# Setup of a masked-attention and experts kernel: mask read as words and first, semaphores raised inside the setup, output weights split during the attention's first turns

## Chip, cores and metric

The kernel runs on one core of one Trainium2 chip, as one launch. The metric is the device time of that launch in microseconds (us); lower is better.

## What is computed

An attention layer (16 heads of 64, one shared key and value head, an added bias per head, a null key) over 16 sequences of 512 rows with 512 features, then a layer of 16 experts to which each expert picks its 512 best rows, then a residual sum. Cut to what matters:

```python
xn = layernorm(x, g_in)
q = (xn @ Wq).reshape(b, n, H, DH) * DH ** -0.5
k, v = split(xn @ Wkv)                      # one key and value head, null_kv put in front
sim = einsum('bhid,bjd->bhij', q, k) + [null_bias, attn_bias]
sim = where(causal_mask, neg, sim)          # keys after the row
sim = where(mask_p[:, None, None, :], sim, neg)   # keys whose mask is False
out = layernorm((softmax(sim) @ v) @ Wo, g_out)
xf = rmsnorm(out) * norm_w
logits = xf @ router_w.T + router_b
idx = top_k(logits.T, 512)                  # 512 rows for each of 16 experts
y = gelu(xf[idx] @ fc1.T + b1) @ fc2.T + b2
return x + gate_weighted_scatter(y, idx)
```

The mask is True only at the padded end of a sequence, so few tiles of 128 keys hold any key that counts. The kernel finds out at run time which pairs of a query tile and a key tile have work, and visits only those.

## The kernel before

A NeuronCore has five instruction streams that wait for each other by semaphores: TensorE (PE), VectorE (DVE), ScalarE (ACT), GpSimd (POOL), and SyncE (SP), which here issues nearly all DMAs of setup and attention. The program has four parts, one behind the other, with a barrier of all five streams between them.

**Setup** (`make_lists`). SP issues eleven loads: the mask, spread to all partitions (`mask8`, 128x8192 bytes), eight small constants, the raw weights `wkv_raw`, `wq_raw`, `wo_raw`. ACT turns the mask into `hidden` (0 or -1e30) and writes the upper parts `wkv_hi`, `wq_hi`, `wo_hi`; the query and key weights are scaled by the gain `g_col` on the way. DVE waits for all seven loads that raise `const_in`, fills some constants, reduces the mask to one flag per key tile (`has`), builds the list of pairs in some forty small steps, and then writes the lower parts `wkv_lo`, `wq_lo`, `wo_lo`. Matrices are kept as an upper and a lower part because each product is done by three matmuls (`matmul3`). SP writes the list (`kl_i`) to DRAM and reads it back as one row.

**Raising semaphores.** `attend` makes 121 semaphores. Every wait of the attention counts from 1, so a block of its own, with a barrier ahead and behind, lets SP raise each by 1.

**Attention** (`attend`). A software pipeline over the pairs: in turn `j` every engine runs its share of pairs `j` to `j-7` in an order written out by hand in its own `turn` function (`on(-2)` means that pair `j-2` exists). Seven turns fill the pipeline (`edge` is true there), a loop runs the middle, seven drain it. In turns 0 to 6 SP also issues `fill(j)`, which writes a seventh of the rows of `xn_dram` with a stand-in, 2304 KB each. Loads take their address from a register that is read from the list. The names for the steps below: `load_query`, `load_key`, `load_bias` on SP; `query_stats`, `key_stats`, `begin_max` (writes `null_dot`) and `add_bias` on DVE; `key_norm` (writes `k_n`) on ACT; `mask_bias` (adds `hide` to the bias) and `null_products` on POOL; `queries` (`wq`) on PE. `spread_w` (128x2048) takes its first data in turn 4, from `weights_in`.

**Routing and experts** (`route`, `experts`). A search for each expert's threshold, then 16 experts, whose weights are streamed in.

## Time and profile before

| what | value |
|---|---|
| device time of three runs | 2178.36, 2172.18, 2176.67 us; median 2176.67 us |
| profiled execution | 2189.1 us, its span 2187.0 us |
| busy share of the span | PE 86%, DVE 73%, ACT 59%, POOL 57% |
| mean granted TensorE clock | 0.945 of full speed |
| DMA | 264.04 MB, mean 121 GB/s |

The span goes from the first instruction to the last of one profiled execution. An engine's busy share is a mean over parts with different limits; what a change in one part is worth has to be read in that part.

### The profile page before, as it was taken

The numbers are of one execution on the slowest core, as the hardware profiler recorded it, in microseconds if no ns is written. First come the engines' busy times: TensorE is split into PE (matmuls) and PEld (weight loads), VectorE is DVE, ScalarE is ACT, GpSimd is POOL, SyncE is SP. The second block draws the span as 40 slices with busy tenths as digits, with TensorE's granted clock in tenths as the row PEclk, the third lists the DMA queues.
The fourth block names the chain that finished last, engine by engine and source line by source line (L and its number), as shares of the span: only waits on it lengthen the run. The fifth ranks groups of instructions, "written<-read, shape, count | busy, mean of one in ns | idle before, by whom it ended". The sixth has DMA issues, their size and how long they took to land.

```text
span 2187.0 us, 41573 instructions
## 1 busy us (share of the span) xinstructions
PE 1887.8 (86%) x12292; PEld 1669.7 (76%) x12292; DVE 1590.0 (73%) x2343; ACT 1286.0 (59%) x2552; POOL 1246.0 (57%) x1203
## 2 busy tenths in 40 slices
PE   0788899988221899999999999999999999999996
PEld 0667787776211788989888888888888888989896
DVE  6577788885676677777777777777777777777763
ACT  3466666664000666766666666666666666666663
POOL 0466677774103547567565675756756567566561
PEclk9989999999555899999999999999999999999998
DMA  3765344332813324335254352443525435244351
GB/s 116 259 199 153 99 124 117 111 88 57 276 38 82 100 96 134 106 121 148 88 140 107 120 140 94 134 109 116 140 97 136 110 111 140 97 139 116 111 125 36
DMA packets 95877, 264.04 MB, mean 121 GB/s; under 512 B 20338, under 2 KB 22098, under 8 KB 93010
## 3 DMA queue, kind: packets, MB, share of 16 engines
q1 hardware_dynamic: 78770, 228.74, 32.6%
q0 software_dynamic: 17056, 34.72, 8.6%
q8 instruction: 21, 0.34, 0.1%
q14 instruction: 30, 0.24, 0.0%
HBM read 224.03 MB, written 56.12 MB: 128 GB/s over the span
## 4 chain that ended last, share of the span: by engine, by line
PE 58%; DVE 5%; issue 3%; ACT 2%; POOL 0%; DMA 0%; DVEq 0%; ACTq 0%; POOLq 0%
PE experts_b_a L1929 16%; PE experts_b_y L255 10%; PE experts_b_y L256 9%; PE experts_b_y L257 9%; PE experts_b_b L1929 8%; PE experts_b_c L1929 3%; DVE experts_named L1774 2%; PE experts_b_turn L1909 2%; DVE experts_x_lo L1798 1%; PE experts_b_c L1918 1%; PE experts_b_turn L1918 1%; ACT experts_h_hi L1712 0%; ACT experts_h L1709 0%; DVE experts_h L1837 0%; ACT experts_y_out L1675 0%
## 5 line engine op out<-in xcount | busy, mean ns | idle before, releaser
L1561 POOL TENSOR_TENSOR experts_s_raw<-experts_w_raw 128x256 f32<-128x256 f32 x128 | 141.0, 1101 | 568.1 <-DMA experts_w_raw<-in_w 567.5
L255 PE MATMUL experts_b_y<-experts_w_hi,experts_h_hi 128*128 128x512 f32 x1024 | 406.7, 397 | 0.0
L256 PE MATMUL experts_b_y<-experts_w_lo,experts_h_hi 128*128 128x512 f32 x1024 | 403.8, 394 | 0.0
L257 PE MATMUL experts_b_y<-experts_w_hi,experts_h_lo 128*128 128x512 f32 x1024 | 399.0, 390 | 0.0
L1929 PE MATMUL experts_b_a<-experts_x_hi,experts_w_hi 128*128 (+1 forms) x1024 | 294.9, 288 | 9.7 <-DVE experts_x_lo L1792 4.1
L1929 PE MATMUL experts_b_a<-experts_x_hi,experts_w_lo 128*128 (+1 forms) x1024 | 290.3, 283 | 0.0
L1929 PE MATMUL experts_b_a<-experts_x_lo,experts_w_hi 128*128 (+1 forms) x1024 | 290.3, 283 | 0.0
L257 PEld LDWEIGHTS experts_b_y<-experts_w_hi,experts_h_lo 128*128 128x128 f32 x1024 | 192.6, 188 | 43.6
L1929 PEld LDWEIGHTS experts_b_a<-experts_x_hi,experts_w_hi 128*128 128x128 f32 x1024 | 195.2, 191 | 29.3 <-issue 8.4
L255 PEld LDWEIGHTS experts_b_y<-experts_w_hi,experts_h_hi 128*128 128x128 f32 x1024 | 194.2, 190 | 23.7
L256 PEld LDWEIGHTS experts_b_y<-experts_w_lo,experts_h_hi 128*128 128x128 f32 x1024 | 194.2, 190 | 20.9
L1929 PEld LDWEIGHTS experts_b_a<-experts_x_lo,experts_w_hi 128*128 128x128 f32 x1024 | 195.7, 191 | 12.5
L1929 PEld LDWEIGHTS experts_b_a<-experts_x_hi,experts_w_lo 128*128 128x128 f32 x1024 | 195.6, 191 | 0.0
L1645 ACT ACTIVATE experts_w_hi<-experts_w_raw 128x768 fp32r<-128x768 f32 x128 | 107.2, 837 | 118.5 <-DMA experts_w_raw<-in_w 118.5
L1757 DVE TENSOR_TENSOR experts_w_lo<-experts_s_raw,experts_w_hi 128x1024 fp32r<-128x1024 f32 x128 | 172.3, 1346 | 2.2 <-ACT experts_w_hi L1649 2.2
L1857 DVE TENSOR_TENSOR experts_h_lo<-experts_h,experts_h_hi 128x512 fp32r<-128x512 f32 x128 | 123.2, 962 | 62.8 <-ACT experts_h_hi L1712 62.8
L1837 DVE TENSOR_TENSOR experts_h<-experts_p_copy,experts_b_c 128x256 f32<-128x256 f32 x128 | 53.6, 419 | 156.5 <-PE experts_b_c L1929 138.7
L1849 DVE TENSOR_TENSOR experts_w_lo<-experts_w_raw,experts_w_hi 128x1024 fp32r<-128x1024 f32 x128 | 164.4, 1284 | 3.6 <-ACT experts_w_hi L1697 3.6
L1562 POOL TENSOR_TENSOR experts_s_raw<-experts_w_raw 128x256 f32<-128x256 f32 x128 | 160.8, 1256 | 0.0
L1929 PE MATMUL experts_b_b<-experts_x_hi,experts_w_hi 128*128 (+1 forms) x512 | 145.9, 285 | 3.2 <-DVE experts_x_lo L1798 3.2
L1649 ACT ACTIVATE experts_w_hi<-experts_s_raw 128x1024 fp32r<-128x1024 f32 x128 | 134.5, 1051 | 19.8 <-POOL experts_s_raw L1566 19.8
L1929 PE MATMUL experts_b_b<-experts_x_hi,experts_w_lo 128*128 (+1 forms) x512 | 145.3, 284 | 0.0
(319 smaller groups left out, 5460.0 us busy)
## 6 DMA issues: line engine op xcount, KB each, us to landing
experts_w_raw<-in_w SPq DMA_DIRECT2D x256, 512.0 KB, 3.3
attend_bias<-in_bias SPq DMA_DIRECT2D x68, 256.0 KB, 3.4
attend_spread_w<-weight_dram SPq DMA_DIRECT2D x34, 512.0 KB, 6.2
xn_dram<-g_out_row SPq DMA_DIRECT2D x6, 2304.0 KB, 9.5
attend_q_x<-in_x SPq DMA_DIRECT2D x17, 256.0 KB, 5.6
attend_k_x<-in_x SPq DMA_DIRECT2D x17, 256.0 KB, 4.9
xn_dram<-attend_xn SPq DMA_DIRECT2D x17, 256.0 KB, 2.0
experts_b_sb<-in_b SPq DMA_DIRECT2D x16, 256.0 KB, 5.0
```

The costliest lines, as they stand in the source:

```text
L255: nc.tensor.matmul(out, lh, rh, start=first, stop=False)
L256: nc.tensor.matmul(out, lh, rl, start=False, stop=False)
L257: return nc.tensor.matmul(out, ll, rh, start=False, stop=last)
L1561: nc.gpsimd.tensor_tensor(s1, a21, a22, ALU.add).then_inc(s_done, 1)
L1562: nc.gpsimd.tensor_tensor(s3, a11, a21, ALU.subtract).then_inc(s_done, 1)
L1645: nc.scalar.activation(w1_hi[:, slot, 0:3, :], w1_raw[:, slot, 1:4, :], ACT.Copy).then_inc(w1_hi_done, 1)
L1649: nc.scalar.activation(w1_hi[:, slot, 3:7, :], s_raw[:, slot, :, :], ACT.Copy)\
L1757: nc.vector.tensor_tensor(w1_lo[:, slot, 3:7, :], s_raw[:, slot, :, :], f32(w1_hi[:, slot, 3:7, :]), ALU.subtract).then_inc(w1_lo_done, 1)
L1837: nc.vector.tensor_tensor(h[:, 0, 0:HALF], p1_copy[:, :], b_c[:, 0:HALF], ALU.add)\
L1849: nc.vector.tensor_tensor(w2_lo[:, slot, :], w2_raw[:, slot, :], f32(w2_hi[:, slot, :]), ALU.subtract)\
L1857: nc.vector.tensor_tensor(h_lo[:, slot, 1, :], h[:, 1, :], f32(h_hi[:, slot, 1, :]), ALU.subtract).then_inc(h_lo_done, 1)
L1929: last = nc.tensor.matmul(target[:, 0:HALF], left, right, start=first and k == 0 and i == 0, stop=last_in and k == 1 and i == 2, skip_grou ...
```

## The change

Seven edits, in the order of the program:

- The DVE no longer waits for the constants at its start; three operations that need them or need nothing (`null_bias`, the last tile of `hidden`, `logits`) move to the end of its setup.
- The mask's bytes are read as 32-bit words by the reduction, a quarter of the elements, and one more operation turns the result into 0 or 1.
- SP's loads are put in another order: the gain, `wkv` and `wq` ahead of the other constants. The single semaphore for raw weights becomes one for each, and the gain has its own.
- The attention's semaphores (now 124, from the table `ATTEND_SIGNALS`) are made ahead of the setup and raised by SP there, behind its loads. The block between setup and attention is gone.
- `wo` is no longer loaded and split in the setup. SP loads it in two halves of 1024 KB into `spread_w` in turns 0 and 1 of the attention; the second load waits for the DVE to be done with the first half.
- ACT writes half of `wo_hi` at the start of turns 1 and 2, the DVE half of `wo_lo` at the start of turns 1 and 2.
- `weights_in` and `project` of the first pair wait for `wo_done`.

```diff
@@ make_lists
-        wo_raw = sb("wo_raw", [P, KO, D])
@@ SP
                 sp.dma_start(mask8[:, :], io["mask"].to_broadcast([P, N])).then_inc(mask_in, 16)
+                sp.dma_start(g_col[:, :], io["g_in"]).then_inc(gain_in, 16)
+                sp.dma_start(wkv_raw[:, :, :], io["wkv"]).then_inc(raw_in[0], 16)
+                sp.dma_start(wq_raw[:, :, :], io["wq"]).then_inc(raw_in[1], 16)
                 sp.dma_start(keep["null_k"][:, :], io["null_k"].to_broadcast([P, DH])).then_inc(const_in, 16)
-                sp.dma_start(g_col[:, :], io["g_in"]).then_inc(const_in, 16)
...
-                sp.dma_start(wkv_raw[:, :, :], io["wkv"]).then_inc(raw_in, 16)
-                sp.dma_start(wq_raw[:, :, :], io["wq"]).then_inc(raw_in, 16)
-                sp.dma_start(wo_raw[:, :, :], io["wo"]).then_inc(raw_in, 16)
+                for group in keep["signals"].values():
+                    for signal in group:
+                        sp.sem_inc(signal, 1)
@@ ACT
-                act.wait_ge(raw_in, 48)
-                act.wait_ge(const_in, 7 * 16)
-                for raw, hi, _ in splits[:2]:
+                act.wait_ge(gain_in, 16)
+                for n, (raw, hi, _) in enumerate(splits):
+                    act.wait_ge(raw_in[n], 16)
                     for k in range(KD):
                         last = nc.scalar.activation(hi[:, k, :], raw[:, k, :], ACT.Copy, scale=g_col[:, k:k + 1])
                     last.then_inc(hi_done, 1)
-                nc.scalar.activation(keep["wo_hi"][:], wo_raw[:], ACT.Copy).then_inc(hi_done, 1)
@@ DVE
-                dve.wait_ge(const_in, 7 * 16)
-                step.inc(nc.vector.tensor_scalar(keep["null_bias"][:, :], keep["null_bias"][:, :], -1.0, None, ALU.mult))
-                step.inc(nc.vector.memset(keep["hidden"][:, NT, :], MASKED))
-                step.inc(nc.vector.memset(keep["logits"][:, :, :], 0.0))
...
-                step.step(nc.vector.tensor_reduce(has[:, :], mask8[:, :].rearrange("p (t j) -> p t j", j=P), AX_X, ALU.max))
+                words = mask8[:, :].bitcast(I32).rearrange("p (t j) -> p t j", j=P // 4)
+                step.step(nc.vector.tensor_reduce(has[:, :], words, AX_X, ALU.max))
+                step.step(nc.vector.tensor_scalar(has[:, :], has[:, :], 0.0, None, ALU.is_gt))
...
-                    else:
-                        step.inc(nc.vector.tensor_tensor(lo[:], raw[:], f32(hi[:]), ALU.subtract))
+                dve.wait_ge(const_in, 6 * 16)
+                step.inc(nc.vector.tensor_scalar(keep["null_bias"][:, :], keep["null_bias"][:, :], -1.0, None, ALU.mult))
+                step.inc(nc.vector.memset(keep["hidden"][:, NT, :], MASKED))
+                step.inc(nc.vector.memset(keep["logits"][:, :, :], 0.0))
@@ attend, SP
-        with nc.Block() as block:
-            @block.sync
-            def _(sp):
-                for s in counted:
-                    sp.sem_inc(s, 1)
...
+                def load_wo(a):
+                    if a == 1:
+                        sp.wait_ge(wo_done, 2)
+                    sp.dma_start(wo_raw, io["wo"][:, half_wo(a), :]).then_inc(wo_in, 16)
...
                 def turn(j, on, upto, edge):
+                    if edge and on(0) and j < 2:
+                        load_wo(j)
@@ attend, ACT
+                def split_wo(a):
+                    act.wait_ge(wo_in, a * 16 + 17)
+                    nc.scalar.activation(keep["wo_hi"][:, half_wo(a), :], wo_raw, ACT.Copy).then_inc(wo_hi_done, 1)
...
                 def turn(j, on, upto, edge):
+                    if edge and on(0) and 0 < j < 3:
+                        split_wo(j - 1)
@@ attend, DVE
+                def split_wo(a):
+                    dve.wait_ge(wo_hi_done, a + 2)
+                    nc.vector.tensor_tensor(keep["wo_lo"][:, half_wo(a), :], wo_raw, f32(keep["wo_hi"][:, half_wo(a), :]),
+                                            ALU.subtract).then_inc(wo_done, 1)
...
                 def turn(j, on, upto, edge):
+                    if edge and on(0) and 0 < j < 3:
+                        split_wo(j - 1)
```

The order of SP's loads in the setup, before (names of tiles and of tensors in DRAM are those of the code):

```order
L127 DMA lists_mask8<-in_mask 128x8192
L128 DMA null_k_row<-in_null_k 128x64
L129 DMA lists_g_col<-in_g_in 128x4
L131 DMA g_out_row<-in_g_out 128x512
L131 DMA norm_w_row<-in_norm_w 128x512
L132 DMA null_bias_row<-in_null_bias 128x16
L133 DMA router_b_row<-in_router_b 128x16
L134 DMA router_wT_sb<-in_router_wT 128x64
L135 DMA lists_wkv_raw<-in_wkv 128x768
L136 DMA lists_wq_raw<-in_wq 128x4096
L137 DMA lists_wo_raw<-in_wo 128x4096
L140 DMA kl_dram<-lists_kl_i 128x2x8 [waits lists_lists_done]
```

After the change, the same place:

```order
L142 DMA lists_mask8<-in_mask 128x8192
L143 DMA lists_g_col<-in_g_in 128x4
L144 DMA lists_wkv_raw<-in_wkv 128x768
L145 DMA lists_wq_raw<-in_wq 128x4096
L146 DMA null_k_row<-in_null_k 128x64
L148 DMA g_out_row<-in_g_out 128x512
L148 DMA norm_w_row<-in_norm_w 128x512
L149 DMA null_bias_row<-in_null_bias 128x16
L150 DMA router_b_row<-in_router_b 128x16
L151 DMA router_wT_sb<-in_router_wT 128x64
L157 DMA kl_dram<-lists_kl_i 128x2x8 [waits lists_lists_done]
```

The gain and two of the raw weights stand directly behind the mask now, and `wo` is not there.

SP at the start of the attention, turn 0, before (`x` rows of the query and the key tile, then the first fill):

```order
L440 DMA attend_null_col<-in_null_v 128x1
L363 TENSOR_LOAD kl_row
...
L400 ISA [waits attend_q_normed]
L400 DMA attend_q_x<-in_x 128x512
...
L395 DMA attend_k_x<-in_x 128x512
L436 DMA xn_dram<-g_out_row 128x9x512
```

After the change, turn 0 and the first row of turn 1:

```order
L461 DMA attend_null_col<-in_null_v 128x1
L433 DMA attend_spread_w<-in_wo 128x2048
L383 TENSOR_LOAD kl_row
...
L414 ISA [waits attend_q_normed0]
L414 DMA attend_q_x<-in_x 128x512
...
L409 DMA attend_k_x<-in_x 128x512
L457 DMA xn_dram<-g_out_row 128x9x512
L433 DMA attend_spread_w<-in_wo 128x2048 [waits attend_wo_done0]
```

Half of `wo` stands ahead of the first query rows, and the other half ahead of everything in turn 1, behind a wait for the DVE.

The DVE from the last step of turn 0 to the first of turn 2, before:

```order
L734 TENSOR_TENSOR attend_qx_lo<-attend_bank1,attend_qx_hi 128x512 [waits attend_qx_hi_done]
L737 BN_STATS attend_q_st<-attend_q_x 128x6 [waits attend_q_scale,attend_q_in]
L740 BN_AGGR attend_q_mv<-attend_q_st 128x2 [waits attend_q_half]
L737 BN_STATS attend_k_st<-attend_k_x 128x6 [waits attend_k_scale,attend_k_in]
L740 BN_AGGR attend_k_mv<-attend_k_st 128x2 [waits attend_k_half]
L734 TENSOR_TENSOR attend_kx_lo<-attend_bank5,attend_kx_hi 128x512 [waits attend_kx_hi_done]
L734 TENSOR_TENSOR attend_qx_lo<-attend_bank1,attend_qx_hi 128x512 [waits attend_qx_hi_done]
L734 TENSOR_TENSOR attend_qT_lo<-attend_bank3,attend_qT_hi 128x512 [waits attend_qT_hi_done0]
L734 TENSOR_TENSOR attend_qT_lo<-attend_bank2,attend_qT_hi 128x512 [waits attend_qT_hi_done1]
```

After the change, the same place:

```order
L763 TENSOR_TENSOR attend_qx_lo<-attend_bank1,attend_qx_hi 128x512 [waits attend_qx_hi_done0]
L907 TENSOR_TENSOR wo_lo<-attend_spread_w,wo_hi 128x2048 [waits attend_wo_hi_done0]
L766 BN_STATS attend_q_st<-attend_q_x 128x6 [waits attend_q_scale0,attend_q_in0]
L769 BN_AGGR attend_q_mv<-attend_q_st 128x2 [waits attend_q_half0]
L766 BN_STATS attend_k_st<-attend_k_x 128x6 [waits attend_k_scale0,attend_k_in0]
L769 BN_AGGR attend_k_mv<-attend_k_st 128x2 [waits attend_k_half0]
L763 TENSOR_TENSOR attend_kx_lo<-attend_bank5,attend_kx_hi 128x512 [waits attend_kx_hi_done0]
L763 TENSOR_TENSOR attend_qx_lo<-attend_bank1,attend_qx_hi 128x512 [waits attend_qx_hi_done0]
L763 TENSOR_TENSOR attend_qT_lo<-attend_bank3,attend_qT_hi 128x512 [waits attend_qT_hi_done0]
L907 TENSOR_TENSOR wo_lo<-attend_spread_w,wo_hi 128x2048 [waits attend_wo_hi_done0]
L763 TENSOR_TENSOR attend_qT_lo<-attend_bank2,attend_qT_hi 128x512 [waits attend_qT_hi_done1]
```

One subtraction stands at the start of turn 1 ahead of the statistics of the next query rows, the other at the start of turn 2 ahead of the second half of the turned queries.

## Rows read from the trace of the kernel before

**Rows 1.** Busy time by stretch: us, engines in turn, PEclk, DMA share, GB/s.
```profile
0.00:43.40 43.40, 0.00 (x0) 0.00 (x0) 31.36 (x64) 17.46 (x11) 4.21 (x15) 1.00 0.36 144
681.00:2187.00 1506.00, 1432.88 (x9792) 1285.15 (x9792) 1093.18 (x1350) 968.81 (x1586) 915.39 (x805) 0.98 0.40 115
```

**Rows 2.** Timeline of DVE in the setup: start, duration, instruction, wait.
```profile
10.66 0.17 DVE L189 TENSOR_SCALAR null_bias_row<-null_bias_row 128x16 f32<-128x16 f32 x1 [10.54 <-DMA router_wT_sb<-in_router_wT]
11.13 0.93 DVE L191 MEMSET logits<- 128x1040 f32 x1 [0.17 <-issue]
12.42 8.68 DVE L201 TENSOR_REDUCE has_key<-lists_mask 128x64 f32<-128x8192 uint8 x1
23.89 0.42 DVE L214 TENSOR_REDUCE lists_begin<-lists_seen_pair 128x64 f32<-128x256 f32 x1
31.48 0.69 DVE L232 TENSOR_REDUCE lists_hit<-lists_hit_k 128x2 f32<-128x512 f32 x1
32.74 0.17 DVE L239 CAST lists_kl_i<-lists_kl 128x16 int32<-128x16 f32 x1
38.92 4.42 DVE L248 TENSOR_TENSOR wo_lo<-lists_wo_raw,wo_hi 128x4096 fp32r<-128x4096 f32 x1
```

**Rows 3.** Timeline of ACT in the setup.
```profile
5.71 7.03 ACT L174 ACTIVATE hidden<-lists_mask 128x8192 bf16<-128x8192 uint8 x1 [3.59 <-DMA lists_mask<-in_mask]
21.39 1.49 ACT L180 ACTIVATE wkv_hi<-lists_wkv_raw,lists_g_col 128x192 fp32r<-128x192 f32 x4 [8.65 <-DMA lists_wo_raw<-in_wo]
22.78 4.25 ACT L180 ACTIVATE wq_hi<-lists_wq_raw,lists_g_col 128x1024 fp32r<-128x1024 f32 x4
26.94 3.60 ACT L182 ACTIVATE wo_hi<-lists_wo_raw 128x4096 fp32r<-128x4096 f32 x1
```

**Rows 4.** DMA in two microseconds of the setup, columns as in group 1.
```profile
12.00:14.00 2.00, 0.00 (x0) 0.00 (x0) 1.94 (x7) 0.74 (x1) 0.00 (x0) 1.00 1.01 434
```

**Rows 5.** Sequencer events on line 124, end of the setup block.
```profile
L124 SPq EVENT_SEMAPHORE  x1: 17/17/17, 43.8 to 43.8; - x1
```

**Rows 6.** Sequencer events on line 383, the block that raises the semaphores.
```profile
L383 SPq DRAIN  x1: 7/7/7, 51.4 to 51.4; - x1
```

**Rows 7.** Timeline of SP's DMA issues, attention's first turns.
```profile
51.63 0.37 SPq L440 DMA_DIRECT2D attend_null_col<-in_null_v  x1
53.05 0.37 SPq L400 DMA_DIRECT2D attend_q_x<-in_x  x1
62.67 0.43 SPq L436 DMA_DIRECT2D xn_dram<-g_out_row  x1
63.90 5.56 SPq L405 DMA_DIRECT2D attend_bias<-in_bias  x4
```

**Rows 8.** Timelines of ACT, DVE and POOL, first turns.
```profile
61.30 0.80 ACT L590 ACTIVATE attend_k_n<-attend_k_x,attend_k_b,attend_k_r 128x512 f32<-128x512 f32 x1
64.50 0.69 DVE L737 BATCH_NORM_STATS2 attend_q_st<-attend_q_x 128x6 f32<-128x512 f32 x1 [2.37 <-DMA attend_q_x<-in_x]
74.71 1.29 POOL L517 TENSOR_TENSOR attend_bias<-attend_bias,attend_hide 128x512 f32<-128x512 f32 x1 [2.90 <-DMA attend_bias<-in_bias]
78.39 1.22 DVE L780 TENSOR_REDUCE attend_null_dot<-attend_q_null 128x16 f32<-128x1024 f32 x1 [0.76 <-POOL attend_q_null L525]
```

**Rows 9.** Matmuls of the first projection, timeline of PE.
```profile
62.84 0.63 PE L256 MATMUL attend_bank<-wq_lo,attend_qx_hi 128*128 128x512 f32 x1
67.75 0.39 PE L256 MATMUL attend_bank<-wq_lo,attend_qx_hi 128*128 128x512 f32 x1
```

**Rows 10.** Busy time by stretch around 90 us, columns as in group 1.
```profile
88.00:90.00 2.00, 0.00 (x0) 0.00 (x0) 1.48 (x5) 1.62 (x5) 0.55 (x1) 1.00 0.79 198
90.00:95.00 5.00, 3.40 (x17) 3.43 (x17) 4.12 (x8) 4.51 (x25) 5.00 (x4) 0.64 0.92 302
```

**Rows 11.** DMA issues of the whole run: count, KB each, median us to landing.
```profile
attend_bias<-in_bias SPq DMA_DIRECT2D x68, 256.0 KB, 3.4
```

**Rows 12.** Line 436, the fills: durations in ns, first and last start.
```profile
L436 SPq DMA_DIRECT2D xn_dram<-g_out_row x7: 428/435/438, 54.6 to 165.3; - x7
```

More of the change, by code:

```diff
@@ L120, in make_lists @@
             sem("setup_step"), sem("lists_done"), sem("lists_out"), sem("lists_in"))
-        splits = ((wkv_raw, keep["wkv_hi"], keep["wkv_lo"]), (wq_raw, keep["wq_hi"], keep["wq_lo"]),
-                  (wo_raw, keep["wo_hi"], keep["wo_lo"]))
+        splits = ((wkv_raw, keep["wkv_hi"], keep["wkv_lo"]), (wq_raw, keep["wq_hi"], keep["wq_lo"]))
         with nc.Block() as block:
```

44 lines of the change are left out of this document (34 added, 10 removed).

## The prediction

> **What bounds the kernel now.** I read the busy time by stretch first. The experts' 1506 us have the PE busy for 1432.88 us, and the change does not touch them [rows 1]. The first 43.4 us, the setup, have no matmul in them, and the DVE is the engine with the most work there, 31.36 us [rows 1]. Nothing of the attention can start before the setup's barrier, so what the last engine of the setup saves comes off the end of the program one for one.
>
> Then the DVE's timeline. It stands still until 10.66, released by the last of the constants, does three small operations, reduces the mask from 12.42 for 8.68 us, goes through the list (done at 32.74 + 0.17 = 32.91) and ends with `wo_lo` at 38.92 + 4.42 = 43.34 [rows 2]. The mask had landed by 5.71, where ACT begins to read it [rows 3]. ACT is not the last: its final operation ends at 30.54 [rows 3].
>
> Then the events of the sequencers. The setup's barrier lets SP go at 43.8 [rows 5]; SP's drain behind the 121 increments is at 51.4 [rows 6], and its first load of the attention is issued at 51.63 [rows 7]. Between 43.8 and 51.63, 7.8 us, no engine computes.
>
> Last, the attention's first turns, where something is added. The chain there, followed back from the DVE's `null_dot` of the first pair: it starts at 78.39, released by POOL's null products; these follow in POOL's order behind `mask_bias` of the pair's third quarter, which starts at 74.71, released by the landing of that bias [rows 8]. The bias was issued in a row of four from 63.90 on, right behind the second fill at 62.67 [rows 7]. So DMA traffic, not an engine, sets the pace of the first two turns.
>
> **The setup's gain.** All on the DVE, each from a row.
> - The reduction starts when the mask has landed, 5.71, and not at 12.42: 6.71 us earlier.
> - The reduction of words has 2048 elements. The trace shows none on 32-bit integers; on f32, 256 elements take 0.42 us and 512 take 0.69 [rows 2], so 0.27 per 256, and 0.69 + 6 x 0.27 = 2.31 us. Bounds: 2.31, and the 8.68 of the bytes if integers are slow. I take 2.31, since the byte row too costs 1.06 ns for each element whatever its width. The comparison on 64 elements costs about 0.2, near the 0.17 of the smallest operations there. The reduction thus ends at 5.71 + 2.31 + 0.2 = 8.22, where it was 21.10.
> - From there to the start of `wo_lo` it was 38.92 - 21.10 = 17.82 us of list and lower parts, unchanged: 26.04. `wo_lo`'s 4.42 us are gone; the three moved operations cost what they did from 10.66 to 11.13 + 0.93 = 12.06, so 1.40. The DVE is done at 27.44 instead of 43.34: **15.9 us**.
>
> Can something else be last? ACT has `hidden` until 5.71 + 7.03 = 12.74, then `wkv_hi` and `wq_hi`, which took from 21.39 to 27.03, 5.64 us [rows 3]: 18.4, if the weights are there. The DVE wants `wq_hi` only about 13 us into its list, at 21.2, so there are 2.8 us to spare. The weights, 2.49 MB behind the mask, need 5.7 us at the 434 GB/s of the setup's full stretch [rows 4], so land around 12. The constants now come behind them, but are wanted at 26.0. The list is ready at 8.22 + (32.91 - 21.10) = 20.0; its way to DRAM and back fits into the 7.4 us left.
>
> The 124 increments go to SP behind ten load issues. At the old pace, 51.4 - 43.8 = 7.6 us, they end near 14, before SP has to send the list at 20.0: hidden. With them goes one of two barriers: **7.8 us**. Gain in all: 15.9 + 7.8 = 23.7 us. It presumes that the trace's pace of the increments is the real one; the bound on the other side is 0 for them.
>
> **The attention's loss.** I keep before's clock in which SP begins at 51.63, so that a difference is a delay.
> - Turn 0: half of `wo`, 1.05 MB, stands ahead of the query's rows. At 434 GB/s it takes 2.4 us; it is issued about 1 us sooner than the query's load at 53.05. Delay of the first query: 1.4 us, between 0 and 2.9 (no head start at all, plus 0.45 for the issue).
> - Turn 1: `k_n` ended at 61.30 + 0.80 = 62.10, now 63.5. Behind it ACT writes its half of `wo_hi`, half of 3.60 us [rows 3], 65.3; then the DVE subtracts, half of 4.42, 67.5, with hand-overs 67.7. ACT and DVE had nothing to do there: the DVE waited for query rows until 64.50 [rows 8].
> - What it does cost is the queue behind the wait. SP's second half of `wo` waits for that subtraction, and behind it in SP's order stand the next query, the next key, the second fill, and the four bias loads. The half is issued at 67.7, the query's load 1.4 us later (51.63 to 53.05), and the second fill 1.6 us after that, at 70.8 instead of 62.67: 8.1 us late.
> - Landing: the second query's rows, 256 KB, come behind the half: 67.7 + 2.4 + 3.4, the median landing of a load of that size [rows 11], is 73.5, where the DVE had them at 64.50 [rows 8]. From there to the bias at 74.71 it was 10.2 us for key, fill and two quarters of the bias, 3.15 MB; they are the same now: 83.7. **9.0 us late**, and with it the null products, `null_dot` and the first scores.
> - The bound below is the same 3.15 MB at 434 GB/s [rows 4], 7.3 us: 6.1 late. Above: 9.0 plus the second split, which stands before work of turn 2, ACT 1.8 and DVE 2.2 us. Query statistics at 73.5, some 7 us of norms, transposes and copies in ACT's order, then 1.8 and 2.2: the DVE ends it near 84.5 and is wanted at `null_dot`, 78.39 + 9.0 = 87.4, so it is hidden. Without that cover it adds 4.0: 13.0.
>
> Later turns: each waits for the one before, and the fills are issued as late as their turns, so I see nothing that gives the 9.0 us back. The waits on `wo_done` in turns 4 and 5 are met long before.
>
> The one rule that speaks against this change stands here. The row: a bias issued about 65.3 lands at 74.7 behind a fill, 9.4 us [rows 7, 8], while the median of all 68 is 3.4 [rows 11]. The Trainium skill, in "DMA: Bandwidth & Descriptors", section "Queues, rings and completion order", says that on each DMA engine descriptors are taken in the order of their ring, and that a completion increment lands only after that engine's earlier writes. By that rule the bias waits for the whole second half and the fill, and the sum is the one above. Were transfers independent of order, the bias, issued at 73.4, would land at 76.8, 2.1 us late, and the change would come to -21.6. The row is on the rule's side.
>
> **Sum.** -15.9 - 7.8 + 9.0 = **-14.7 us**. The profiled execution of 2189.1 us becomes 2174.4. The runs shown have their median at 2176.67, 12.4 lower than the profiled one; taken off that, 2162.0 us, -0.7%. A measurement of this kernel tells 0.3%, 6.5 us, from no change.
>
> **Rivals.**
> 1. The likeliest, as above: 62 in 100. With the bounds 6.1 and 13.0 it reaches from -17.6 to -10.7, so 2159.1 to 2166.0.
> 2. The splits and loads cost nothing, since the fill's traffic is not what the turn waits for: -23.7, 2153.0. For it: ACT and DVE wait there anyway. Against it: the bias row with its wait for a DMA [rows 8]. 13 in 100.
> 3. The setup gives less: the words cost what the bytes did (-14.7 + 6.4 = -8.3, 2168.4), or the increments are that slow only while they are recorded (-14.7 + 7.8 = -6.9, 2169.8). For the second: the profiled execution is longer than the runs. 12 in 100.
> 4. The second load waits so long that the bias misses its turn, and the pipeline loses a whole one. The seven fills are issued from 54.6 to 165.3, so a first turn lasts 110.7 / 6 = 18.5 us [rows 12]: -23.7 + 18.5 = -5.2, 2171.5, no change that can be told. 9 in 100.
> 5. The other side: the two halves each cost a turn, because ACT, DVE and SP each wait for the other in a ring (SP's loads for the DVE's split, that for ACT's, that for the query's rows). 37.0 - 23.7 = +13.3, 2190.0, slower. It decides from a loss of 30.2 us on. Against it: my count has the ring closed within 9 us. 4 in 100.
>
> The PE's clock is a smaller rival inside the first. The first projection has matmuls of 0.63 us at 62.84 and of 0.39 at 67.75 [rows 9], and after 88 to 90, where the PE did nothing, the granted clock of 90 to 95 is 0.64 of full [rows 10], so part of it at the lower of its two levels, 1.2 and 2.4 GHz. In turn 1 the PE would now wait some 4 us for the late query. Between the two rows of group 9 eleven matmuls ran; as many at the longer time, 11 x 0.24, are 2.6 us: -12.1, 2164.6, if nothing covers them. The scores wait for the late `null_dot` anyway, so I count 0 and give it 15 of the 62. The skill's "TensorE: Matmul & The Clock Gate", section "HAM oscillation", says that a wait between bursts of matmuls makes the clock fall; by that rule the matmuls after the wait are the slow ones, as at 90.
>
> Faster by over 0.3%: rivals 1 to 3, 0.87. Within: rival 4, 0.09. Slower: rival 5, 0.04. The range for 8 in 10 takes in rivals 1 to 3 down to 2152 and reaches to 2170.
>
> **What would show it.** Right: the reduction starts near 5.7 and takes about 2.3 us; no operation on `wo` in the setup; the first load of the attention near 27.9; SP's second fill some 19 us after its first load instead of 11; `mask_bias` of the first pair about 32.1 us after it instead of 23.1, still released by a DMA. Wrong: a setup whose last engine is ACT, waiting for weights; an integer reduction of 8 us; a later turn that takes the 8 us back.

## The result

The kernel after the change took 2167.73 us in the median of 12 runs (2160.0 to 2173.56), the kernel before 2176.19 beside it (2169.82 to 2182.41). The ratio is 0.9958, interval 0.9941 to 0.9975: faster by 9.1 us, between 5.4 and 12.8. It was timed twice more, each time beside the kernel before, with ratios of 0.9940 (0.9915 to 0.9966) and 0.9970 (0.9950 to 0.9990). The three, weighted by their intervals, give 0.9958, or 9.0 us, between 6.5 and 11.5. Forecast were 14.7 us and 2162.0: right in sign, and the time lies in the range (2152 to 2170), but 5.7 us above the forecast.

**The setup** does what was forecast. Busy time by stretch of the kernel after, columns as in [rows 1]:

```profile
0.00:27.70 27.70, 0.00 (x0) 0.00 (x0) 20.80 (x64) 13.85 (x10) 4.22 (x15) 1.00 0.41 151
664.10:2158.30 1494.20, 1430.04 (x9792) 1283.43 (x9792) 1082.58 (x1348) 969.13 (x1586) 908.73 (x805) 0.98 0.40 116
```

The setup is 27.7 us long instead of 51.6. The experts have the same 9792 matmuls as in [rows 1]; the change does not touch them, and that their stretch is shorter here is not its doing (see what spreads the time, below). The DVE's timeline answers to [rows 2]:

```profile
5.47 2.29 DVE L214 TENSOR_REDUCE has_key<-lists_mask 128x64 f32<-128x2048 int32 x1 [4.06 <-DMA lists_mask<-in_mask]
7.80 0.19 DVE L215 TENSOR_SCALAR has_key<-has_key 128x64 f32<-128x64 f32 x1
...
19.60 0.17 DVE L253 CAST lists_kl_i<-lists_kl 128x16 int32<-128x16 f32 x1
...
26.25 0.93 DVE L263 MEMSET logits<- 128x1040 f32 x1 [0.17 <-issue]
```

The reduction now waits for the mask itself, starts at 5.47 and takes 2.29 us for 2048 words, where 8.68 were needed for the bytes. The list is ready at 19.77, and the last operation ends at 27.18, forecast 27.44. SP's issues answer to [rows 7]:

```profile
27.68 0.37 SPq L461 DMA_DIRECT2D attend_null_col<-in_null_v  x1
28.09 0.42 SPq L433 DMA_DIRECT2D attend_spread_w<-in_wo  x1
29.56 0.36 SPq L414 DMA_DIRECT2D attend_q_x<-in_x  x1
...
45.26 0.35 SPq L433 DMA_DIRECT2D attend_spread_w<-in_wo  x1
46.38 0.34 SPq L414 DMA_DIRECT2D attend_q_x<-in_x  x1
...
47.90 0.44 SPq L457 DMA_DIRECT2D xn_dram<-g_out_row  x1
49.12 6.44 SPq L419 DMA_DIRECT2D attend_bias<-in_bias  x4
```

The attention's first load is issued at 27.68 (forecast 27.9), 23.95 us earlier than at 51.63. The second half of `wo` is issued at 45.26. The waits of SP's queue, us in total, times, longest:

```profile
SPq L433 <- DVE wo_lo L907: 13.7, 1, 13.7
```

**The attention's first turns** lose more than forecast. Timelines of DVE, POOL, PE and ACT, which answer to [rows 8]:

```profile
42.94 2.29 DVE L907 TENSOR_TENSOR wo_lo<-attend_spread_w,wo_hi 128x2048 fp32r<-128x2048 f32 x1 [1.81 <-ACT wo_hi L699]
51.34 0.69 DVE L766 BATCH_NORM_STATS2 attend_q_st<-attend_q_x 128x6 f32<-128x512 f32 x1 [6.11 <-DMA attend_q_x<-in_x]
...
61.43 4.31 DVE L907 TENSOR_TENSOR wo_lo<-attend_spread_w,wo_hi 128x2048 fp32r<-128x2048 f32 x1 [1.81 <-ACT wo_hi L699]
65.66 0.68 DVE L763 TENSOR_TENSOR attend_qT_lo<-attend_bank,attend_qT_hi 128x512 fp32r<-128x512 f32 x1
...
67.22 1.22 DVE L809 TENSOR_REDUCE attend_null_dot<-attend_q_null 128x16 f32<-128x1024 f32 x1
...
59.94 1.30 POOL L540 TENSOR_TENSOR attend_bias<-attend_bias,attend_hide 128x512 f32<-128x512 f32 x1 [1.70 <-DMA attend_bias<-in_bias]
61.19 2.40 POOL L548 TENSOR_TENSOR attend_q_null<-attend_q,null_k_row 128x1024 f32<-128x1024 f32 x1
63.55 4.54 POOL L540 TENSOR_TENSOR attend_bias<-attend_bias,attend_hide 128x512 f32<-128x512 f32 x2
...
54.90 1.08 PE L981 MATMUL attend_bank<-ident,attend_q_n 128*128 128x128 f32 x4 [5.25 <-ACT attend_q_n L613]
55.78 1.91 PE L981 MATMUL attend_bank<-ident,attend_q 128*128 128x128 f32 x8
...
57.81 1.08 ACT L609 ACTIVATE attend_qT_hi<-attend_bank 128x512 fp32r<-128x512 f32 x2 [1.11 <-PE attend_bank L981]
58.78 0.81 ACT L613 ACTIVATE attend_k_n<-attend_k_x,attend_k_b,attend_k_r 128x512 f32<-128x512 f32 x1
59.49 1.91 ACT L699 ACTIVATE wo_hi<-attend_spread_w 128x2048 fp32r<-128x2048 f32 x1
```

Read it in the distance from the attention's first load. `mask_bias` of the first pair starts at 59.94 - 27.68 = 32.26, still released by a DMA; before it was 23.08. So up to here 9.2 us are lost, forecast 9.0. POOL's null products end at 63.59. In [rows 8] `null_dot` followed them at once. Now it starts at 67.22, 3.6 us behind them, and no longer waits for POOL: the DVE is still at the second subtraction for `wo_lo`, from 61.43 for 4.31 us, while the first one took 2.29. Then come the second half of the turned queries and the query statistics. `null_dot` is 39.5 us behind the first load instead of 26.8: **12.8 us lost instead of 9.0**. In the program's time it is 78.39 - 67.22 = 11.2 us earlier, and not 14.7.

### The profile page after: what moved, and what is told of

Same layout as the page of the kernel before. It is cut to its first block, busy times and chain, and to the rows that moved or that the text cites. A ratio compares the mean times of both kernels' runs of the same rounds, so it can differ in the third digit from the quotient of the medians.

```text
span 2158.3 us, 41572 instructions
## 1 busy us (share of the span) xinstructions
PE 1884.4 (87%) x12292; PEld 1668.8 (77%) x12292; DVE 1572.8 (73%) x2345; ACT 1286.3 (60%) x2553; POOL 1241.5 (58%) x1203
## 4 chain that ended last, share of the span: by engine, by line
PE 59%; DVE 4%; issue 2%; ACT 2%; POOL 0%; DMA 0%; DVEq 0%; ACTq 0%; POOLq 0%
PE experts_b_a L1967 16%; PE experts_b_y L270 10%; PE experts_b_y L271 10%; PE experts_b_y L272 10%; PE experts_b_b L1967 8%; PE experts_b_c L1967 4%; DVE experts_named L1812 2%; PE experts_b_turn L1947 2%; DVE experts_x_lo L1836 1%; PE experts_b_c L1956 1%; PE experts_b_turn L1956 1%; ACT experts_h_hi L1750 0%; ACT experts_h L1747 0%; DVE experts_h L1875 0%; POOL experts_rows_meta L1615 0%
## 5 line engine op out<-in xcount | busy, mean ns | idle before, releaser
L1599 POOL TENSOR_TENSOR experts_s_raw<-experts_w_raw 128x256 f32<-128x256 f32 x128 | 146.1, 1142 | 562.8 <-DMA experts_w_raw<-in_w 561.9
L271 PE MATMUL experts_b_y<-experts_w_lo,experts_h_hi 128*128 128x512 f32 x1024 | 403.5, 394 | 0.0
L270 PEld LDWEIGHTS experts_b_y<-experts_w_hi,experts_h_hi 128*128 128x128 f32 x1024 | 194.1, 190 | 23.7
L1602 POOL TENSOR_TENSOR experts_s_raw<-experts_s_raw,experts_w_raw 128x256 f32<-128x256 f32 x128 | 148.0, 1157 | 0.0
L1600 POOL TENSOR_TENSOR experts_s_raw<-experts_w_raw 128x256 f32<-128x256 f32 x128 | 147.1, 1149 | 0.0
L1687 ACT ACTIVATE experts_w_hi<-experts_s_raw 128x1024 fp32r<-128x1024 f32 x128 | 134.7, 1052 | 17.8 <-POOL experts_s_raw L1604 17.8
```

The costliest lines, as they stand in the source:

```text
L270: nc.tensor.matmul(out, lh, rh, start=first, stop=False)
L271: nc.tensor.matmul(out, lh, rl, start=False, stop=False)
L1599: nc.gpsimd.tensor_tensor(s1, a21, a22, ALU.add).then_inc(s_done, 1)
L1600: nc.gpsimd.tensor_tensor(s3, a11, a21, ALU.subtract).then_inc(s_done, 1)
L1602: nc.gpsimd.tensor_tensor(s2, s1, a11, ALU.subtract).then_inc(s_done, 1)
L1687: nc.scalar.activation(w1_hi[:, slot, 3:7, :], s_raw[:, slot, :, :], ACT.Copy)\
```

## The experiments

The change of a time is the ratio's distance from 1 times the median of the kernel before in the same comparison (2171.5 to 2176.2 us). The first `null_dot` of the two traces of before is at 78.39 and 78.00, mean 78.2.

| kernel | first load, us | first `null_dot`, us | against 78.2 | time against before, us |
|---|---|---|---|---|
| after | 27.68 | 67.22 | -11.0 | -9.1 (-12.8 to -5.4) |
| after, second time | 28.16 | 67.15 | -11.0 | -13.0 (-18.5 to -7.4) |
| after, third time | 27.57 | 66.72 | -11.5 | -6.5 (-10.9 to -2.2) |
| bytes | 34.12 | 73.27 | -4.9 | -2.0 (-6.3 to +2.6) |
| own block | 35.92 | 75.06 | -3.1 | +0.9 (-3.3 to +5.0) |
| wo only | 47.49 | 86.60 | +8.4 | +10.4 (+6.1 to +14.6) |
| second split early | 27.93 | 63.36 | -14.8 | -20.6 (-28.0 to -13.0) |
| two buffers | 27.84 | 60.38 | -17.8 | -18.7 (-25.4 to -11.7) |
| split in the setup | 32.12 | 58.04 | -20.2 | -23.7 (-31.1 to -16.3) |
| loads in the setup | 28.19 | 54.38 | -23.8 | -23.5 (-30.6 to -16.5) |
| loads in the setup, again | 28.09 | 54.36 | -23.8 | -22.8 (-27.4 to -18.5) |

In all rows but one the interval holds the place of the first `null_dot`; in the third timing of the kernel after it ends 0.6 us short. That place is thus a measure of this change, and it repeats better than the time: it lies within 0.5 us in the traces of one kernel. One pattern is left open. The kernels that keep the wait in SP's queue and the late second split (after with its three timings together, bytes, own block, wo only) all took 2 to 4 us more than their place says, each within its interval.

**The setup's parts.** First, the reduction over bytes again:

```diff
-                words = mask8[:, :].bitcast(I32).rearrange("p (t j) -> p t j", j=P // 4)
-                step.step(nc.vector.tensor_reduce(has[:, :], words, AX_X, ALU.max))
-                step.step(nc.vector.tensor_scalar(has[:, :], has[:, :], 0.0, None, ALU.is_gt))
+                step.step(nc.vector.tensor_reduce(has[:, :], mask8[:, :].rearrange("p (t j) -> p t j", j=P), AX_X, ALU.max))
```

> The kernel after the change, with the reduction over the mask's bytes instead of its words (the comparison behind it goes with it). Theory: 8.7 us instead of 2.3 for the reduction and 0.2 less for the comparison, all on VectorE's way through the setup; attention's first load at 33.8 to 34.1 instead of 27.7, the time 6.2 us over the unchanged kernel after. Rival (the setup then waits less for the weights, as ScalarE's splits are done in any case): 4 us or less.

```profile
5.74 8.69 DVE L213 TENSOR_REDUCE has_key<-lists_mask 128x64 f32<-128x8192 uint8 x1 [4.33 <-DMA lists_mask<-in_mask]
...
34.12 0.37 SPq L459 DMA_DIRECT2D attend_null_col<-in_null_v  x1
```

It starts where the words did and takes 8.69 us. The first load comes at 34.12, 6.4 us later, and the time lies 7.0 us nearer to before than the 9.0 of the three timings of after. The words are worth what their duration says. It is the trace that rules out the rival's 4 us or less; the time alone, with intervals of 4.4 and 2.5 us to each side, does not.

Second, the increments back in a block of their own:

```diff
-                for group in keep["signals"].values():
-                    for signal in group:
-                        sp.sem_inc(signal, 1)
...
+        with nc.Block() as block:
+            @block.sync
+            def _(sp):
+                for s in counted:
+                    sp.sem_inc(s, 1)
```

> The kernel after the change, with the increments of attention's signals taken out of the setup and put into a block of their own, as before the change. Theory: the block and its barrier cost 7.8 us, attention's first load at 35.3 to 35.6 instead of 27.7, the time 7 to 8.5 us over the unchanged kernel after. Rival (the increments are slow only in a profiled execution, where each one is recorded): the trace shows the 7.8 us and the time no more than 2 us.

The first load comes at 35.92, 8.2 us later than at 27.68, and the time is 9.9 us above that of after by those 9.0, with intervals of 4.1 and 2.5 us to each side. So the increments cost in runs without a profile too; the rival's 2 us or less lie outside. The time alone does not tell 7.8 from 14.

Third, the kernel before with the move of `wo` alone; the setup's other edits are undone:

```diff
-        wo_raw = sb("wo_raw", [P, KO, D])
-                sp.dma_start(wo_raw[:, :, :], io["wo"]).then_inc(raw_in, 16)
-                nc.scalar.activation(keep["wo_hi"][:], wo_raw[:], ACT.Copy).then_inc(hi_done, 1)
...
+                def load_wo(a):
+                    if a == 1:
+                        sp.wait_ge(wo_done, 2)
+                    sp.dma_start(wo_raw, io["wo"][:, half_wo(a), :]).then_inc(wo_in, 16)
```

> The kernel before the change, with one part of it alone: the output weights leave the setup and are loaded and split in the attention's first turns, in the one idle buffer. The mask is read as bytes and behind nothing new, the increments stand in their own block. Theory: the setup loses 4.4 us and the load of 2 MB ahead of its lists, so attention's first load comes at 46 to 47.5 instead of 51.6; the first null_dot comes 39.5 us behind it instead of 26.8, so 7.5 to 9 us later in all, and the time is 5 to 9 us over that of the kernel before. Rival (loss in the first turns is made good later): no slower than the kernel before.

Alone this part makes the kernel slower: 0.48% (0.28 to 0.67). The first load comes 4.1 us earlier than at 51.63 and `null_dot` 8.2 us later than at 78.39. The gain of the change is that of the reduction's early start (from 12.42 to 5.47, 6.95 us), of the words and of the increments; this part takes some of it back. No run has the early start alone.

**Where the attention loses.** The second split one turn earlier, on ACT behind its first copy of turn 1's queries, on DVE behind turn 1's key statistics; ACT's side:

```diff
-                    if edge and on(0) and 0 < j < 3:
-                        split_wo(j - 1)
+                    if edge and on(0) and j == 1:
+                        split_wo(0)
...
                         keep_queries(j - 1, 0)
+                    if edge and on(0) and j == 1:
+                        split_wo(1)
```

> The kernel after the change, with both engines' work on the second half of the output weights one turn earlier: ScalarE's copy behind its first copy of the queries of turn 1, VectorE's subtraction behind the statistics of the keys of turn 1 (in turn 2 it stood ahead of everything). Theory (the second split is not hidden: VectorE took 4.31 us for it, beside two additions of GpSimd, with nothing else ahead of the first null_dot): the first null_dot comes 3 to 4 us earlier, at 35.5 to 36.5 us from attention's first load instead of 39.5, and the time falls from 2168 to about 2164.5. Rival (the turn is late because of the loads alone, and GpSimd's null products or the first queries end last anyway): null_dot stays within 1 us of 39.5 and the time within 1 us of 2168.

```profile
52.98 2.26 DVE L909 TENSOR_TENSOR wo_lo<-attend_spread_w,wo_hi 128x2048 fp32r<-128x2048 f32 x1
...
63.36 1.22 DVE L811 TENSOR_REDUCE attend_null_dot<-attend_q_null 128x16 f32<-128x1024 f32 x1 [0.69 <-POOL attend_q_null L548]
...
53.33 2.05 POOL L503 TENSOR_SCALAR attend_q_b<-attend_q_mv,attend_q_r 128x1 f32<-128x1 f32 x1 [0.21 <-POOL attend_q_r L498]
...
56.48 0.27 POOL L503 TENSOR_SCALAR attend_k_b<-attend_k_mv,attend_k_r 128x1 f32<-128x1 f32 x1 [0.21 <-POOL attend_k_r L498]
...
63.28 2.53 POOL L540 TENSOR_TENSOR attend_bias<-attend_bias,attend_hide 128x512 f32<-128x512 f32 x2
```

`null_dot` is 35.4 us behind the first load (63.36 - 27.93), 4.1 us earlier than in the kernel after, and is again released by POOL's null products. This is 8.7 us of loss, which is the forecast's 9.0 with its cover in place. The time fell further than expected, but its interval holds the 14.8. The DVE's row is of interest too: the same subtraction took 2.26 us here. POOL began its `q_b` of one column at 53.33, while the subtraction ran, and was done only at 55.38, 2.05 us later; the subtraction ended at 55.24. The same operation for the key took 0.27.

The load of the second half without its wait, into the idle buffer of the scores:

```diff
-        wo_raw = spread_w[:, :, :, :].rearrange("p w g q -> p (w g q)").rearrange("p (k d) -> p k d", d=D)
+        wo_raw = (spread_w[:, :, :, :].rearrange("p w g q -> p (w g q)").rearrange("p (k d) -> p k d", d=D),
+                  sc[:, :, :].rearrange("p h q -> p (h q)").rearrange("p (k d) -> p k d", d=D))
...
-                    if a == 1:
-                        sp.wait_ge(wo_done, 2)
-                    sp.dma_start(wo_raw, io["wo"][:, half_wo(a), :]).then_inc(wo_in, 16)
+                    sp.dma_start(wo_raw[a], io["wo"][:, half_wo(a), :]).then_inc(wo_in, 16)
```

> The kernel after the change, with the second half of the output weights loaded into another idle buffer (the scores'), so that its load waits for no split: the queue of loads no longer stands 13.7 us at that load, and the second tile of queries is loaded behind it at once. Traffic and splits are the same. Theory (the prologue is late because the queue of loads waits for VectorE's first split): the second query statistics come at 17.5 to 19 us from attention's first load instead of 23.7, bounded now by VectorE's first split, the first null_dot comes 4 to 6 us earlier than 39.5, and the time is 2162 to 2164. Rival (the traffic of the 2 MB in the first turns is what makes it late): null_dot at 38 or later, the time within 1.5 us of 2168.

```profile
31.75 0.63 SPq L432 DMA_DIRECT2D attend_sc<-in_wo  x1
38.16 0.34 SPq L415 DMA_DIRECT2D attend_q_x<-in_x  x1
...
45.13 0.69 DVE L765 BATCH_NORM_STATS2 attend_q_st<-attend_q_x 128x6 f32<-128x512 f32 x1 [0.39 <-DMA attend_q_x<-in_x]
...
54.73 4.16 DVE L906 TENSOR_TENSOR wo_lo<-attend_sc,wo_hi 128x2048 fp32r<-128x2048 f32 x1 [1.82 <-ACT wo_hi L698]
...
60.38 1.22 DVE L808 TENSOR_REDUCE attend_null_dot<-attend_q_null 128x16 f32<-128x1024 f32 x1
...
54.34 2.40 POOL L547 TENSOR_TENSOR attend_q_null<-attend_q,null_k_row 128x1024 f32<-128x1024 f32 x1
```

Traffic is the same, but the second query's load is issued at 38.16 instead of 46.38. The query statistics come 17.3 us behind the first load instead of 23.7, and `null_dot` 32.5 instead of 39.5: 7.0 us of the 12.8 hang on the wait of SP's queue, more than the 4 to 6 expected. The rival, that the traffic makes the turn late, is out: `mask_bias` starts at 53.08, 25.2 us behind the first load, so that at most 2.2 us are left to it there. The other 3.6 us lie behind POOL's null products, where the subtraction again is: it takes 4.16 us, as again it starts 0.4 us behind their start.

The weights loaded and split in the setup again, all else after the change:

```diff
+        wo_raw = sb("wo_raw", [P, KO, D])
+                sp.dma_start(wo_raw[:, :, :], io["wo"]).then_inc(raw_in[2], 16)
+                act.wait_ge(raw_in[2], 16)
+                nc.scalar.activation(keep["wo_hi"][:], wo_raw[:], ACT.Copy).then_inc(hi_done, 1)
+                dve.wait_ge(hi_done, 3)
+                step.inc(nc.vector.tensor_tensor(keep["wo_lo"][:], wo_raw[:], f32(keep["wo_hi"][:]), ALU.subtract))
```

> The kernel after the change, with the output weights loaded and split in the setup again (last there, whole, in a buffer of their own); the rest of the change stays. Theory: attention's first load comes 4.4 us later (near 32.1 instead of 27.7) and its first turns take what they took before the change (the first null_dot 26.8 us behind the first load instead of 39.5), so the first null_dot comes 8.4 us earlier in all, and the time is 2159 to 2160.5. Rival (what the first turns lose is given back in later turns, as the two single traces seem to show: 12.8 us at the first pair, 4.4 at the twelfth): the time is 2168 or more, as only the 4.4 us of the setup count.

```profile
27.26 4.36 DVE L269 TENSOR_TENSOR wo_lo<-lists_wo_raw,wo_hi 128x4096 fp32r<-128x4096 f32 x1
...
58.04 1.22 DVE L800 TENSOR_REDUCE attend_null_dot<-attend_q_null 128x16 f32<-128x1024 f32 x1 [0.49 <-POOL attend_q_null L545]
...
32.12 0.37 SPq L460 DMA_DIRECT2D attend_null_col<-in_null_v  x1
```

The setup is 4.4 us longer, as the subtraction's 4.36 us say, and the first turns are those of before: `null_dot` 25.9 us behind the first load, [rows 8] have 26.8. The time follows: 23.7 us below before. That the later turns give the loss back is refuted: this kernel would then have to be slower than the kernel after.

The experiments point to a version with neither the split in the setup nor a wait in the attention: both halves are loaded last in the setup, into two buffers that are idle until the attention's turn 2, and are split in turn 1, by ACT at its start and by DVE behind the key statistics. The loads, and DVE's side:

```diff
                 sp.dma_start(keep["router_wT"][:, :, :], io["router_wT"]).then_inc(const_in, 16)
+                for a, raw in enumerate((spread_w[:, :, :, :].rearrange("p w g q -> p (w g q)"),
+                                         sc[:, :, :].rearrange("p h q -> p (h q)"))):
+                    sp.dma_start(raw.rearrange("p (k d) -> p k d", d=D),
+                                 io["wo"][:, a * KO // 2:(a + 1) * KO // 2, :]).then_inc(keep["signals"]["wo_in"][0], 16)
...
-                    if edge and on(0) and j < 2:
-                        load_wo(j)
...
                         key_stats(j)
+                    if edge and on(0) and j == 1:
+                        split_wo(0)
+                        split_wo(1)
```

> The kernel after the change, with both halves of the output weights loaded in the setup, last in the queue, into two buffers of the attention that are idle until its turn 2 and beyond; both splits stand in turn 1 (ScalarE's at its start, VectorE's behind the statistics of the keys). Nothing in the attention waits for a load of weights. Theory (only what stands ahead of the first null_dot counts): attention's first load stays near 27.7 to 28.5, the first null_dot comes 27 to 31 us behind it, so 9 to 12.5 us earlier than in the kernel after the change, and the time is 2155 to 2159, below the kernel with the split in the setup. Rival (splits beside the first turns cost more than their place shows, through the clock or the shared memory): no better than the kernel with the split in the setup.

```profile
28.19 0.37 SPq L460 DMA_DIRECT2D attend_null_col<-in_null_v  x1
...
36.00 0.34 SPq L420 DMA_DIRECT2D attend_q_x<-in_x  x1
...
43.07 2.26 DVE L905 TENSOR_TENSOR wo_lo<-attend_spread_w,wo_hi 128x2048 fp32r<-128x2048 f32 x1
45.24 2.28 DVE L905 TENSOR_TENSOR wo_lo<-attend_sc,wo_hi 128x2048 fp32r<-128x2048 f32 x1
...
54.38 1.22 DVE L807 TENSOR_REDUCE attend_null_dot<-attend_q_null 128x16 f32<-128x1024 f32 x1 [1.21 <-POOL attend_q_null L545]
...
42.97 2.40 POOL L500 TENSOR_SCALAR attend_q_b<-attend_q_mv,attend_q_r 128x1 f32<-128x1 f32 x1 [0.21 <-POOL attend_q_r L495]
45.46 2.12 POOL L493 TENSOR_SCALAR attend_k_r<-attend_k_mv 128x1 f32<-128x1 f32 x1
```

The whole of the setup's gain arrives: `null_dot` is 26.2 us behind a first load at 28.19. Both subtractions lie where the DVE waited anyway, and now it is POOL that waits for them (2.40 and 2.12 us for operations on one column), which `null_dot` does not feel. Beside the kernel after, on one chip:

> The variant with the output weights loaded in the setup and split in turn 1, once more, beside the kernel after the change on the same chip. Theory (the place of the first null_dot decides: 54.4 us here, 67.2 in the kernel after, 78.2 in the kernel before): 20 to 26 us below the kernel before, and 10 to 15 us below the kernel after. Rival (it differs from the kernel after only by the chip on which it ran): within 6 us of the kernel after.

> The kernel after the change, unchanged, for the third time, beside the variant with the loads in the setup. Theory: 9 to 13 us below the kernel before, with the first null_dot at 67.0 to 67.5 us. Rival (the prediction's sum, in which the second split was hidden): 14 us or more below.

The variant took 2148.11 us and the kernel after 2166.00, ratios to before 0.9895 (0.9874 to 0.9915) and 0.9970 (0.9950 to 0.9990). They do not overlap: this version beats both kernels, by 1.05% and, from the two ratios, 0.75%. Against the split in the setup (0.9891) the time shows no difference (0.9892 and 0.9895), though `null_dot` comes 3.7 us earlier; that this version is the faster of the two was expected and is not shown. The kernel after came out 6.5 us below before, less than expected.

**What spreads the time.** The kernel after beside three of the variants above, and the kernel before, each a second time:

> The kernel after the change once more, unchanged, beside the next three. Theory (what the time shows is where the first pairs stand): the first null_dot is 11.2 us earlier than before the change (67.2 against 78.4 in the first traces), so the time is 10 to 13 us below that of the kernel before; the 8.5 us of the first timing are this, drawn a little high. Rival (something behind the first turns takes gain away, which the four variants, 18 to 23 us below the kernel before, had not): 6 to 9 us below again, and the pairs behind the tenth stand nearer to those of before than the first ones by as much.

> The kernel before the change once more, unchanged, for a second trace: the first one, of 2187.0 us, is longer than nearly every timed run, and its sixteen steps between the first and the last null_dot take 408.8 us against 400.4 and 403.5 in the two traces of the kernel after the change. Theory (these steps and the stage of the experts differ from one execution to the next, and the change has no part in it): the first null_dot again within 0.5 us of 26.8 behind attention's first load, but a span of 2165 to 2180, with sixteen steps of 400 to 409 us. Rival (the kernel before the change takes longer steps, so the change gives something back in the later turns): sixteen steps of 408 us or more again.

The kernel after came out 13.0 us below before this time. Its three timings together, 9.0 us (6.5 to 11.5), leave room for the theory of the first of these two texts, 10 to 13, and for its rival, 6 to 9, by which something behind the first turns takes some gain away; the time does not decide between them.

From the first to the last `null_dot`, sixteen steps, it is 408.8 and 402.0 us in the two traces of before, and 400.4, 403.5 and 416.1 in the three of after. So neither does before have long steps of its own (the rival there), nor after; they differ from one execution to the next by more than the whole effect. So does the stage of the experts: from its first `experts_s_raw` on POOL to the end it is 1502.5 and 1490.2 us before, 1494.2, 1491.6 and 1490.6 after. Two steps each of the kernel after, first and third time, columns as in [rows 1]:

```profile
286.93:315.07 28.14, 25.48 (x142) 21.51 (x142) 22.41 (x42) 17.53 (x57) 19.33 (x22) 0.94 0.38 103
315.07:340.14 25.07, 23.93 (x142) 20.32 (x142) 21.49 (x41) 17.41 (x57) 19.12 (x22) 1.00 0.42 116
```
```profile
297.69:325.69 28.00, 25.52 (x142) 21.61 (x142) 22.75 (x42) 17.53 (x57) 19.19 (x22) 0.94 0.37 104
325.69:351.15 25.46, 23.94 (x142) 20.33 (x142) 21.33 (x42) 17.41 (x57) 19.32 (x22) 1.00 0.42 114
```

Among the nine steps from the sixth to the fourteenth, the first trace of after has one of 28 us at a granted clock of 0.94, the third has three; the others there, at full clock, last 25.0 to 26.3 us. The two steps more make 5.8 of the 15.7 us between these traces; 4.4 us are in the first two steps, and the rest is spread. The 0.94 is a mean over the step: for some of it the clock stood at the lower of its two levels, 1.2 and 2.4 GHz. What makes it fall in one execution and not in the next no run here settles. It is why a trace's span (2157.8 to 2174.1 for one kernel) must not be taken for the effect of a change of 10 us.

## Why the prediction was right in sign and too large

- **The setup's gain, -15.9 and -7.8.** Both terms held: 23.95 us at the first load, for 23.7. The price of the words, for which the trace had no row, was 2.29 us, forecast 2.31 from a line through two f32 rows. Rival 3, that the setup gives less, is out in both its forms, by the duration of the reduction and by the time of the own block. The time alone would not have shown that: 2167.73 is nearest to this rival's 2168.4 and lies outside the first rival's 2159.1 to 2166.0.
- **The first query**, 1.4 us late in the sum, between 0 and 2.9. Its statistics are 34.87 - 27.68 = 7.2 us behind the first load, 4.2 before: 2.9 to 3.0 late, the upper bound. `wo` goes out 0.4 us behind the null column, and the query's load 1.9 us behind it instead of 1.4. With the same loads ahead of it the early split and two buffers have it 2.2 to 2.3 us late.
- **The queue behind the wait**, the mechanism of the loss: right. SP waits 13.7 us at the second half for the DVE's subtraction, and the query, fill and biases stand behind it; without the wait 7.0 us come back. `mask_bias` at 32.26 was forecast at 32.1. That it fits to 0.2 us is partly luck: the second query's statistics came 1.8 us later than forecast, and from them to `mask_bias` it took 8.6 us instead of the 10.2 carried over from before.
- **Ring order.** With transfers independent of order `mask_bias` would have started at 76.8 in the forecast's clock, and the change would have come to -21.6. It started at 59.94 + 23.95 = 83.9: the bias that it waited for was issued at 51.63 and took 8.2 us to land, where the median of all 68 in this trace is 3.3. The Trainium skill, "DMA: Bandwidth & Descriptors", "Queues, rings and completion order", has the rule that each DMA engine takes its descriptors in the order of their ring and that a completion increment lands behind that engine's earlier writes. The trace agrees with the rule. No run tells the order from the mere sharing of engines that were busy all the time (DMA share 1.05 from 52 to 60).
- **The step that failed: "so it is hidden",** said of the second split, where the DVE was to end it near 84.5 and be wanted at 87.4. In that clock it ended at 65.74 + 23.95 = 89.7, 5.2 us late, and the upper bound of 13.0, named for this case, came true (12.8). That the two agree so well is luck: the bound was 9.0 plus 4.0 for ACT and DVE, the trace has 9.2 up to `mask_bias` and 3.6 between the end of POOL's null products and `null_dot`. The 5.2 us are, by the rows: the second query's statistics at 23.7 behind the first load instead of 21.9, 1.8; from there to the subtraction's start 10.1 us instead of 8.8, 1.3; the subtraction 4.31 instead of 2.2, 2.1. Of these the last is shown by experiment (2.26 us where POOL's products do not run, 4.0 to 4.5 in each of the seven traces that leave it in turn 2), and the whole by the earlier split, which gave 4.1 us back.
- **The clock**, a rival inside the first, counted at 0. The PE waited 5.25 us before 54.90 and its granted clock between 55 and 60 was 0.54, so mostly at the lower level:

```profile
55.00:60.00 5.00, 5.00 (x25) 5.00 (x26) 2.08 (x3) 3.52 (x7) 0.73 (x3) 0.54 1.05 374
```

The twelve transposes ahead of the turned queries ran from 54.90 to 57.69, 2.79 us. In PE's timeline of the kernel before they are

```profile
70.73 0.60 PE L945 MATMUL attend_bank<-ident,attend_q_n 128*128 128x128 f32 x4
71.17 1.04 PE L945 MATMUL attend_bank<-ident,attend_q 128*128 128x128 f32 x8
```

and ran from 70.73 to 72.21, 1.48 us. ACT's copies of the turned queries at 57.81 wait for them, and the second `wo_hi` stands behind these. So the 1.3 us that the clock cost lie on the way to the late subtraction, and are of the size of the 1.3 us above. That they are the same is argued, not shown: no run took the clock alone away, and with two buffers, at a granted clock of 1.00 from 44 to 60, the way from the statistics to the subtraction was still 9.6 us long, there with the PE at the first queries until 49. With the early second split the clock was as low (0.50 from 52 to 60), and the loss was 8.7 us. The Trainium skill, "TensorE: Matmul & The Clock Gate", "HAM oscillation", says that waits between bursts make the clock fall; the trace agrees, with 0.54 behind a wait of 5.25 us.
- **Rivals 4 and 5**, a turn or two lost, and rival 2, nothing lost, did not happen.

The cause of the doubled subtraction can be read from the rows. POOL's null products run from 61.19 to 63.59. The DVE's subtraction, begun at 61.43, ends at 65.74, 2.15 us behind their end, about its own length. All seven traces with this split in turn 2 have it end 2.15 to 2.16 us behind the null products, whether it began 0.01 us behind their start (4.53 us long) or 0.52 (4.02 us): its end hangs on theirs, not on its own start. POOL's additions begin at 63.55 and last 4.54 instead of the 2.53 of the variant with the early split, so end 2.35 us behind the subtraction. Each ran alone, one after the other; in the two variants with early splits it is POOL that stands still until the subtraction is done. The Trainium skill, "SBUF — State Buffer", section "Who interferes with whom", has this rule: a DVE instruction with two inputs in SBUF shares a read interface with GpSimd's reads, and whichever comes second is fully blocked until the first is done. The traces agree, with about 2 us blocked on either side; in one row, `q_b` at 42.97 in the version with the loads in the setup, POOL's record starts 0.1 us ahead of the subtraction's, and it is still POOL that is held. The sum had taken the price of the split from the setup, where nothing blocked it.

## What to carry to other kernels

Work that is moved beside idle time is hidden only if it also ends before the next thing in its engine's order is wanted; add up first how late its own inputs are, since a margin of 2.9 us was no cover here. A duration of a two-input VectorE operation measured while GpSimd stood still is a lower bound for a place where GpSimd reads SBUF (2.3 us became 4.0 to 4.5 here). A load that waits for the reuse of a buffer holds up every load behind it in its engine's order: a second idle buffer gave 7 us here, and placing the loads ahead of the loop, with both splits in turn 1, gave all of the 12.8.

## What was not expected of the hardware

- A GpSimd operation on one column, 0.27 us otherwise, took 2.05 to 2.40 us when it began during, or 0.1 us ahead of, a VectorE subtraction of 128x2048 with two inputs in SBUF.
- A sequence of 124 semaphore increments on SP in its own block cost 8.2 us in the trace, and the time rose by as much within its interval; behind the setup's loads, where SP waits for the list anyway, no delay from it shows.
- The sixteen steps of one program's attention differed by 15.7 us from one execution to another (400.4 to 416.1 us), in part through steps of 28 us at a granted clock of 0.94 among steps of 25 to 26 at full clock. In two traces (own block, and the third of after) the second pair already comes 19.0 to 19.6 us behind the first instead of 16.4 to 16.6 as in the other traces of after, bytes and wo only; why stays open.
